# Moving most of the weight preparation of a two-layer graph network from setup to the head of the second edge pass

**Profile.** One profiled execution on the slowest core, in us unless ns is written; L12 is line 12 of the kernel. 1 busy time (PEld: TensorE's weight loads), 2 busy tenths in 40 slices (PEclk: granted clock), 3 DMA queues, 4 the chain that ended last, 5 costly groups with the idle time before them and its releaser, 6 DMA issues. The chain is left out here.

```text
span 3350.3 us, 71403 instructions
## 1 busy us (share of the span) xinstructions
PE 3049.2 (91%) x22455; PEld 2856.2 (85%) x22455; DVE 2253.5 (67%) x5385; ACT 1674.0 (50%) x2843; POOL 2234.1 (67%) x2266
## 2 busy tenths in 40 slices
PE   2777799979999999999999997887899999999997
PEld 2555799979999999999999997776799999999997
DVE  4878588846666666666666665565477777777776
ACT  0222233323333333333333333444588888888887
POOL 4776688757666666666666663443677777777774
PEclk7999899989999999999999999999899999999999
DMA  4777555557666666766666763555665556555553
GB/s 119 207 206 204 162 183 179 165 164 192 188 189 188 189 188 186 190 188 188 189 188 187 188 188 110 147 165 155 129 169 160 153 159 163 157 165 156 159 159 106
DMA packets 298987, 572.11 MB, mean 171 GB/s; under 512 B 94618, under 2 KB 172832, under 8 KB 298912
## 3 DMA queue, kind: packets, MB, share of 16 engines
q0 software_dynamic: 92512, 257.11, 33.2%
q1 hardware_dynamic: 124864, 147.06, 15.0%
q10 hardware_dynamic: 81536, 167.01, 13.5%
HBM read 403.50 MB, written 167.49 MB: 170 GB/s over the span
## 5 line engine op out<-in xcount | busy, mean ns | idle before, releaser
L875 ACT ACTIVATE d_hT_hi<-d_psH 128x512 fp32r<-128x512 f32 x392 | 234.4, 598 | 723.8 <-PE d_psH L153 723.8
L801 POOL DMA_INDIRECT d_pg<-p_tab,d_slot x392 | 401.1, 1023 | 204.5 <-issue 155.9
L1190 POOL DMA_INDIRECT f_ag<-agg_tab,f_slot x392 | 398.5, 1017 | 168.4 <-issue 154.2
L810 POOL DMA_INDIRECT d_qg<-q_tab,d_slot x392 | 407.9, 1040 | 119.5 <-issue 119.5
L150 PE MATMUL d_psZ<-w2r_hi,d_hT_hi 128*128 128x256 f32 x1568 | 394.0, 283 | 0.0
L151 PE MATMUL d_psZ<-w2r_lo,d_hT_hi 128*128 128x256 f32 x1568 | 393.7, 284 | 0.0
L904 DVE SCALAR_TENSOR_TENSOR d_hT_lo<-d_psH,d_hT_hi 128x512 fp32r<-128x512 f32 x392 | 270.1, 689 | 169.2 <-ACT d_hT_hi L875 169.1
L150 PE MATMUL d_psH<-d_xT_hi,w1r_hi 128*128 128x512 f32 x784 | 343.7, 438 | 0.0
L921 DVE TENSOR_TENSOR d_zs<-d_psZ,d_xb 128x512 f32<-128x512 f32 x196 | 135.6, 692 | 304.8 <-PE d_psZ L153 300.3
L151 PE MATMUL d_psH<-d_xT_lo,w1r_hi 128*128 128x512 f32 x784 | 309.8, 395 | 0.0
L151 PEld LDWEIGHTS d_psZ<-w2r_lo,d_hT_hi 128*128 128x128 f32 x1568 | 296.9, 189 | 8.1
(11 more groups left out here) (194 smaller groups left out, 9515.4 us busy)
## 6 DMA issues: line engine op xcount, KB each, us to landing
d_x<-in_x SPq DMA_DIRECT2D x98, 512.0 KB
x_tab<-d_x ACTq DMA_DIRECT2D x98, 512.0 KB, 4.1
f_x<-x_tab SPq DMA_DIRECT2D x98, 512.0 KB, 6.1
out_rows<-f_o ACTq DMA_DIRECT2D x98, 512.0 KB, 3.5
p_tab<-e_p ACTq DMA_DIRECT2D x49, 512.0 KB
e_line<-in_dst_line SPq DMA_DIRECT2D x144, 128.5 KB, 4.1
xT_tab<-e_xT ACTq DMA_DIRECT2D x49, 256.0 KB, 4.8
e_x<-xT_tab SPq DMA_DIRECT2D x49, 256.0 KB, 3.8
```

Of the source, the lines that this page charges most:

```text
L801: pool.indirect_dma_start(out=pg[u][:, j, :], out_offset=None, in_=p1_tab, in_offset=at(slot[u][:, j:j + 1]), bounds_check=bound, oob_is_e ...
L810: pool.indirect_dma_start(out=qg[u][:, j, :], out_offset=None, in_=q2_tab, in_offset=at(slot[u][:, j:j + 1]), bounds_check=bound, oob_is_e ...
L875: act.activation(hT[0][u][:, m, :], psH[m % 2][:], ACT.Relu).then_inc(h_hi, 1)
L1190: pool.indirect_dma_start(out=ag[u][:, j, :], out_offset=None, in_=agg_tab, in_offset=at(slot[u][:, j:j + 1]), bounds_check=bound, oob_is_ ...
```

**Timings so far.**

| what | before |
| --- | --- |
| median of three runs | 3354.41 us |
| profiled execution, its own time | 3352.05 us |
| profiled execution, its span | 3350.3 us |
| TensorE busy | 3049.2 us (91%) |
| VectorE busy | 2253.5 us (67%) |
| ScalarE busy | 1674.0 us (50%) |
| GpSimd busy | 2234.1 us (67%) |
| chain that ended last, TensorE's share | 25% |

**Computes.**

```python
# N = 50000 nodes, E = 12500 edges sorted by dst, D = 256, hidden 512, 64 edge features
def sage(h, Wl, b, Wr):
    agg = segment_sum(h[src], dst, N) * inv_deg[:, None]
    return agg @ Wl.T + b + h @ Wr.T

h = relu(sage(x, W1l, b1, W1r))
z = sage(h, W2l, b2, W2r)
x = layernorm(x + z)

polarity = clip(edge_attr[:, 0:1], 0, 1)
e = relu(edge_attr[:, 1:] @ W_e1.T + b_e1) @ W_e2.T + b_e2
edge_emb = (e * (polarity + 0.01)) @ W_le.T + b_le
aggr = segment_sum(relu(x[src] + edge_emb), dst, N)
h = (x + aggr) @ W_g1.T + b_g1
hn = (h - mean(h)) * rsqrt(var(h) + 1e-5) * ln_g + ln_b
out = layernorm(x + relu(hn) @ W_g2.T + b_g2)
```

**Change tried.** Setup keeps the index numbers, b_e2, W1l, b1 and b2, and VectorE splits only W1l there. All other weights are issued by SP after the tables, count on a semaphore of their own (`late.landed`) that setup does not wait for, and go to buffers that live through both first edge passes. The fold on TensorE and all other splits stand at the head of `edge1`, in front of its pipelines; TensorE waits there for the first four split steps (W1r and W2l).

```diff
+@dataclass
+class Late:
+    raw: dict
+    we2: object
+    ...
+    landed: object
+    n: int = 0
+
+def late_weights(nc, ctx, W):
+    sb, _, _, S = tools(nc, ctx, "l_")
+    return Late(raw={n: sb(n + "_raw", W[n][0].shape) for n in W if n not in ("wc", "w1l")},
+                we2=sb("we2_raw", (P, KD, D)), wle=sb("wle_raw", (P, KD, D)), be2_wide=sb("be2_wide", (P, KD, P)),
+                bg={n: sb(n + "_bg", (P, D)) for n in "uo"}, bg_hi=sb("bg_hi", (P, D), F32R), bg_lo=sb("bg_lo", (P, D)),
+                landed=S.sem("landed"))

 setup, SP:
+            def later(tile, src):
+                sp.dma_start(tile, src).then_inc(late.landed, 16)
+                late.n += 1
...
-            weight(raw["we1"][0:FE, 0, :], A["we1_t"])
-            weight(raw["we1"][FE:FE + 1, 0, :], A["be1"].unsqueeze(0))
-            for tile, src in ((we2, "we2"), (wle, "wle_t"), (raw["w1l"], "w1l_t"), (raw["w1r"], "w1r_t"),
-                              (raw["w2l"], "w2l_t"), (raw["w2r"], "w2r_t"), (raw["wg1"], "wg1_t"),
-                              (raw["wg2"], "wg2_t")):
-                weight(tile[:], A[src].rearrange("(k p) n -> p k n", p=P))
+            weight(w1l_raw[:], A["w1l_t"].rearrange("(k p) n -> p k n", p=P))
             for name in B:
                 weight(B[name][:], A[name].unsqueeze(0).to_broadcast((P, A[name].shape[0])))
-            (bg1, bg2, ln_g, ln_b and ble, as below)
...
             table(pol_tab, pol_t[0:NT, :])
+            later(late.raw["we1"][0:FE, 0, :], A["we1_t"])
+            later(late.raw["we1"][FE:FE + 1, 0, :], A["be1"].unsqueeze(0))
+            for tile, src in ((late.raw["w1r"], "w1r_t"), (late.raw["w2l"], "w2l_t"), (late.we2, "we2"),
+                              (late.wle, "wle_t"), (late.raw["w2r"], "w2r_t"), (late.raw["wg1"], "wg1_t"),
+                              (late.raw["wg2"], "wg2_t")):
+                later(tile[:], A[src].rearrange("(k p) n -> p k n", p=P))
+            for n, name in (("u", "bg1"), ("o", "bg2")):
+                later(late.bg[n][:], A[name].unsqueeze(0).to_broadcast((P, D)))
+            later(cols["ln_g"][:], A["ln_g"])
+            later(cols["ln_b"][:], A["ln_b"])
+            for c in range(KD):
+                later(cols["ble"][:, c:c + 1], A["ble"][c * P:(c + 1) * P].unsqueeze(1))
             sp.wait_ge(tables, 16 * n_tables[0])

 setup, VectorE:
             dve.wait_ge(w_in, 16 * n_w[0])
-            for name in raw:
...
+            hi, lo = W["w1l"]
+            done(dve.tensor_copy(hi[:], w1l_raw[:]))
+            done(dve.tensor_tensor(lo[:], w1l_raw[:], fl(hi[:]), ALU.subtract))

 edge1, TensorE (taken from setup):
+            pe.wait_ge(late.landed, 16 * late.n)
+            for m in range(KD):
+                for c in range(KD):
+                    pe.matmul(ps_wc[:, m * D:(m + 1) * D], late.we2[:, c, m * P:(m + 1) * P], late.wle[:, c, :],
+                              start=(c == 0), stop=(c == KD - 1))
+            for c in range(KD):
+                mm = pe.matmul(ps_bc[:, 0:D], late.be2_wide[:, c, :], late.wle[:, c, :], start=(c == 0),
+                               stop=(c == KD - 1))
+            mm.then_inc(folded, 1)
+            pe.wait_ge(split, 4)
             pipelined(pe, NB, [(turn_p, 1), (h, 1), (q, 4)])

 edge1, VectorE, ahead of its pipeline (taken from setup):
+            dve.wait_ge(late.landed, 16 * late.n)
+            for name in ("w1r", "w2l", "w2r", "wg1", "wg2", "we1"):
+                hi, lo = W[name]
+                done(dve.tensor_copy(hi[:], late.raw[name][:]))
+                done(dve.tensor_tensor(lo[:], late.raw[name][:], fl(hi[:]), ALU.subtract))
+            done(dve.tensor_tensor(ones2[:], ident[:, 0:1].to_broadcast((P, P)), ident[:, 1:2].to_broadcast((P, P)),
+                                   ALU.add))
+            for n in "uo":
+                done(dve.tensor_copy(late.bg_hi[:], late.bg[n][:]))
+                done(dve.tensor_tensor(late.bg_lo[:], late.bg[n][:], fl(late.bg_hi[:]), ALU.subtract))
+                done(dve.tensor_scalar(late.bg_lo[:], late.bg_lo[:], ident[:, 1:2], None, ALU.mult))
+                done(dve.scalar_tensor_tensor(out=bias2[n][:], in0=fl(late.bg_hi[:]), scalar=ident[:, 0:1],
+                                              in1=late.bg_lo[:], op0=ALU.mult, op1=ALU.add))
+            dve.wait_ge(folded, 1)
+            done(dve.tensor_copy(late.raw["bc"][FE:FE + 1, 0, :], ps_bc[FE:FE + 1, 0:D]))
+            (cast and subtraction of bc and of the folded wc)
```

More of the change, by code:

```diff
@@ L3 @@
 from contextlib import ExitStack
+from dataclasses import dataclass
 F32 = mybir.dt.float32
@@ L159, in turned @@
     return pe.matmul(ps, tile, ident, start=fresh, stop=closed, is_transpose=True, skip_group_check=True)
+@dataclass
+class Late:
+    raw: dict
+    we2: object
+    wle: object
+    be2_wide: object
+    bg: dict
+    bg_hi: object
+    bg_lo: object
+    landed: object
[6 more added lines that the diff above has]
+                landed=S.sem("landed"))
 def build_program(nc, A, out):
@@ L196, in build_program @@
             inv_deg = edges.enter_context(nc.sbuf_tensor("inv_deg", (P, NT), F32))
-            setup(nc, A, W, B, ones2, bias2, cols, ident, minus_half, idx_tab, pol_tab, slot_tab, p1_tab, q2_tab,
-                  agg_tab)
+            late = late_weights(nc, edges, W)
+            setup(nc, A, W, B, late, cols, ident, minus_half, idx_tab, pol_tab, slot_tab, p1_tab, q2_tab, agg_tab)
             edge0(nc, A, W, B, ident, idx_tab, inv_deg, slot_tab, xT_tab, p1_tab)
-            edge1(nc, A, W, B, ident, idx_tab, inv_deg, slot_tab, xT_tab, p1_tab, q2_tab)
+            edge1(nc, A, W, B, late, ones2, bias2, ident, idx_tab, inv_deg, slot_tab, xT_tab, p1_tab, q2_tab)
         dense1(nc, A, W, ident, minus_half, slot_tab, p1_tab, q2_tab, x1_tab)
@@ L203, in build_program, with setup @@
         dense2(nc, W, ones2, bias2, cols, ident, minus_half, slot_tab, x1_tab, agg_tab, out)
-def setup(nc, A, W, B, ones2, bias2, cols, ident, minus_half, idx_tab, pol_tab, slot_tab, p1_tab, q2_tab,
-          agg_tab):
+def setup(nc, A, W, B, late, cols, ident, minus_half, idx_tab, pol_tab, slot_tab, p1_tab, q2_tab, agg_tab):
     ctx = ExitStack()
@@ L215, in setup @@
         sem = S.sem
-        raw = {n: sb(n + "_raw", W[n][0].shape) for n in W if n != "wc"}
-        we2 = sb("we2_raw", (P, KD, D))
-        wle = sb("wle_raw", (P, KD, D))
+        w1l_raw = sb("w1l_raw", W["w1l"][0].shape)
         be2 = sb("be2_col", (P, KD))
-        be2_wide = sb("be2_wide", (P, KD, P))
         zeros = sb("zeros", (P, D))
@@ L234, in setup @@
         pol_t = sb("pol_t", (P, P))
-        bg = {n: sb(n + "_bg", (P, D)) for n in "uo"}
-        bg_hi = sb("bg_hi", (P, D), F32R)
-        bg_lo = sb("bg_lo", (P, D))
         no_slot = sb("no_slot", (P, NPAD // P), I32)
-        ps_wc = ps("ps_wc", KD * D)
-        ps_bc = ps("ps_bc")
         ps_pol = ps("ps_pol")
         w_in, small_in, const, tables = sem("w_in"), sem("small_in"), sem("const"), sem("tables")
-        folded, pol_ok, pol_turned, pol_kept, step, idx_ok = (sem(n) for n in (
-            "folded", "pol_ok", "pol_turned", "pol_kept", "step", "idx_ok"))
+        pol_ok, pol_turned, pol_kept, step, idx_ok = (sem(n) for n in (
+            "pol_ok", "pol_turned", "pol_kept", "step", "idx_ok"))
         n_small, n_w, n_tables = [0], [0], [0]
@@ L299, in _ @@
             pool.memset(pol[:], 0.0).then_inc(const, 1)
-            pool.memset(raw["bc"][:], 0.0).then_inc(const, 1)
+            pool.memset(late.raw["bc"][:], 0.0).then_inc(const, 1)
             pool.wait_ge(const, 6)
@@ L318, in _ @@
             for k in range(KD):
-                done(dve.tensor_scalar(be2_wide[:, k, :], zeros[:, 0:P], be2[:, k:k + 1], None, ALU.add))
+                done(dve.tensor_scalar(late.be2_wide[:, k, :], zeros[:, 0:P], be2[:, k:k + 1], None, ALU.add))
             done(dve.tensor_scalar(pol_c[:], pol_in[:], 0.0, 1.0, ALU.max, ALU.min))
@@ L357, in _ @@
             pe.transpose(ps_pol[:, 0:P], pol[:], ident[:]).then_inc(pol_turned, 1)
[L358 to L367, removed]
 def edge0(nc, A, W, B, ident, idx_tab, inv_deg, slot_tab, xT_tab, p1_tab):
@@ L551, in _, with edge1 @@
             pipelined(dve, NB, [(ranks, 1), (scan, 2), (inverse, 2), (lo, 3), (rows, 5)])
-def edge1(nc, A, W, B, ident, idx_tab, inv_deg, slot_tab, xT_tab, p1_tab, q2_tab):
+def edge1(nc, A, W, B, late, ones2, bias2, ident, idx_tab, inv_deg, slot_tab, xT_tab, p1_tab, q2_tab):
     ctx = ExitStack()
@@ L573, in edge1 @@
         ps_h = [ps("ps_h0", KH * BATCH), ps("ps_h1", KH * BATCH)] * (TURN[0] // 2)
+        ps_wc = ps("ps_wc", KD * D)
+        ps_bc = ps("ps_bc")
         ps_q = [ps("ps_q0"), ps("ps_q1")] * (TURN[0] // 2)
@@ L581, in edge1 @@
             "s_ok", "s_hi", "s_lo", "inv_ok", "q_ps", "q2_ok"))
+        folded, split = sem("folded"), sem("split")
         block = ctx.enter_context(nc.Block())
@@ L693, in _, with done @@
             dve.wait_ge(line_ok, 1)
```

(14 more changed lines are left out.)

**Forecast.** The prediction took setup, which nothing overlaps and VectorE ends, to delay the first edge pass. From 3354.4 us it took 19.4 for the earlier start, added 1.5 for index loads and 0.5 for VectorE: 3337.0 us, range 3328 to 3346.

**Effect.** About level: a run takes 0.47% less time than it did.

The changed kernel takes 3339.6 us (median of seven runs, 3333.09 to 3346.6), the kernel before 3355.3 us (median of seven, 3348.09 to 3359.18). The ratio is 0.9953, with a 95% interval of 0.9939 to 0.9968: faster by 15.7 us by the medians. The execution profiled after took 3339.6 us, with a span of 3337.8 us.

The account below looks back on a forecast made before the run.

Parts of the forecast that it names:

- Setup ends with SP instead of VectorE: End of setup: SP finishes issuing near 17.5 us, the first pass starts near 18.5, 19.4 us earlier.
- The first index loads stand behind the weights: Start of the first edge pass: index loads queue behind about 3.0 MB of weights still in flight; 1.5 us charged.
- The splits fit into the idle head of the second pass: Head of second pass: 15.4 us of VectorE splits finish before TensorE needs the low part, some 2 us to spare.
- The 0.5 us charged because VectorE would be behind: Second pass, after the moved splits: VectorE runs a little behind, costing 0.5 us.
- Everything later moves as a block: All that follows shifts by the same time; no further gain or loss was charged.

**Why the prediction was right.**

The forecast was 3337 us with a range of 3328 to 3346, faster by over 0.3% with a chance of 0.86. Measured were 3339.6 us, a ratio of 0.9953 (0.9939 to 0.9968). The main cause of the gain is that 15.4 us of splits left setup, where every engine waited for them, and went to the head of the second pass, where TensorE had nothing to do. With the fold and the splits put back into setup, and the new order of the transfers kept, the kernel took 3355.47 us, a ratio of 1.0005 (0.9995 to 1.0015) to the kernel before.

Step by step:

- **Setup ends with SP instead of VectorE.** Right; the term was too small. The prediction let SP issue until 17.5 us, as before, and the first pass start 19.4 us earlier. SP was done at 15.70 us and the pass started 21.2 us earlier. The two transfers of W_g1 and W_g2 held SP for 2.62 us before and 1.05 us after the change. This scatters: in three traces of the new setup the pass started at 16.68, 16.68 and 18.06 us, in three of the old one at 37.86, 38.94 and 38.39.
- **The first index loads stand behind the weights.** Right in kind: charged 1.5 us, measured 2.6 us (5.34 us to the first gather instead of 2.73; in two more traces it took 4.50 and 6.05). With setup waiting until the weights had landed, the load took 2.75 us again, but the pass started 4.75 us later; that kernel took 3340.62 us, ratio 0.9955 (0.9941 to 0.997). So letting the weights land beside the first pass is worth nothing that the times can show; not doing the splits in setup is.
- **The splits fit into the idle head of the second pass.** Right, but with less room than the forecast's 2 us. TensorE's first product followed its transposes by 1.59 us, by 1.62 before, so nothing waited for a split; the low part of x was done less than a microsecond ahead. Nine more splits at that place, about 13 us, made TensorE wait 12.62 us and brought the ratio to 0.998 (0.9969 to 0.9991), some 9 us over the changed kernel. The 0.5 us charged because VectorE would be behind came near by luck. From the fourth batch on ScalarE takes TensorE's results 14.15 us earlier than before, where the pass itself started 14.55 us earlier, which is 0.4 us lost; but VectorE was not behind: it stood idle for 6.31 us before the third low part of x. What TensorE waited for was gathered rows, 1.01 and 1.95 us in the first four batches after the change and 1.05 us before, and this used up a lead of 1.9 us with which its first transposes had come. Over the whole pass such a charge cannot be seen: it took 352.55, 353.27 and 349.83 us in three traces of the kernel before, 353.82 and 349.72 us in two of the changed kernel.
- **"Everything later moves as a block."** This step failed in one place, the first pass. Behind the second pass it held: from there to the end all eight traces took 2655.2 to 2657.2 us. But from the first gather of the first pass to the start of the second pass 301.0, 301.2 and 301.9 us went by in three traces of the kernel before, and 305.0 and 309.2 us in two of the changed kernel. The forecast had no term for this. With the start 1.8 us better, the load 1.1 us worse and the first pass 4.0 us longer, the forecast's 3337.0 us becomes 3340.3 us, beside 3339.6 us measured. That this comes so near is partly luck. Between the two profiled executions 18.6 us are won before the first gather, and 4.0 us in the first pass, 1.3 us in the second and 0.8 us behind it are lost: 12.5 us, which is their difference (3352.05 less 3339.6). The medians differ by 15.7 us, since the profiled execution of the kernel before was 3.3 us below its median.

Why the first pass became longer stays open. It is not the weights in flight: with none in flight the stretch took 306.0 us. Other buffer addresses are not excluded: with the late buffers in place but the splits in setup it took 303.5 us, in one trace, above the three of the kernel before and below the four others (304.6 to 309.2). And over the 240 us that begin 20 us after the first gather the DMA engines were busy 0.75 to 0.77 of the time at 199 to 202 GB/s in three traces of the kernel before, but 0.78 to 0.81 at 197 to 199 GB/s in all five with the late buffers, this one included. Whether that lengthens the pass is not shown. GpSimd sets the pace of the pass, with issues of gathers and scatters back to back, 0.3 us apart; the time from the first to the last issue does not separate the kernels (276.8 to 281.2 us with the splits in setup, 278.1 to 282.0 without). What follows the last issue took 21.4 to 24.2 us in the one group and 23.0, 25.6, 26.5 and 28.2 us in the other. No run tells what lengthens it. Part may be scatter, which reaches 4.2 us between two traces of one kernel.

At the head of the second pass the slot gather that GpSimd issued at 332.45 us took 1.58 us across a cast of 0.43 us, but the one at 331.13 us took only 1.01 us though a cast of 0.69 us began just after it; without casts, before the change, the first four took 1.00 to 1.10 us. The Trainium skill says in "SBUF — State Buffer", section "SBUF: two separate sides", that while VectorE runs a two-port operation, which an fp32 copy within SBUF triggers, GpSimd is locked out and cannot write the descriptors of a transfer it issues. The trace agrees in part at most: a gather at 343.52 us took 1.51 us beside a subtraction and a comparison, without any cast, and no run shows whether these casts, from f32 to fp32r, count as such copies. The first transposes of the pass were not delayed: they came 15.6 us after its start, 17.5 before.

**What to carry to other kernels.**

Preparation that only a later stage needs can leave a stage where all engines wait for it, if some later place has an idle engine for just as long; count that room against the first operand the busy engine will ask for, not against an engine's average share. Here 15.4 us fitted with under 1 us to spare, and 13 us more cost 9 us though VectorE is idle for a third of the span. A stage that starts earlier need not last as long as it did: compare its length, in more than one trace of each kernel, before the gain at its start is booked in full.

**What the runs showed of the hardware.**

The clock column and the durations can disagree. The kernel before ran its fold in setup and stood at a granted clock of 0.50, that is 1.2 of 2.4 GHz, at the start of the first pass; after the change, with one transpose in setup, the same stretch reads 1.00. With the splits and the fold put back into setup it reads 0.50 again. Windows of the kernel before and of the kernel after:

```profile
37.00:57.00 20.00, 2.66 (x10) 1.86 (x10) 6.53 (x14) 2.48 (x3) 12.97 (x12) 0.50 0.42 92
```

```profile
17.00:37.00 20.00, 2.66 (x10) 1.86 (x10) 5.12 (x13) 2.19 (x3) 11.88 (x11) 1.00 0.50 109
```

Yet the first four transposes took the same time in both timelines, before and then after:

```profile
45.50 1.11 PE L159 MATMUL e_ps_x<-ident,e_xs 128*128 128x128 f32 x4 [21.43 <-DMA e_xs<-in_x,e_idx]
```

```profile
26.64 1.12 PE L160 MATMUL e_ps_x<-ident,e_xs 128*128 128x128 f32 x4 [20.15 <-DMA e_xs<-in_x,e_idx]
```

The busy time of the ten matmuls in the two windows, 2.66 us, is equal too. Later in the first pass of the kernel before, at 308.53 us and after an idle time of 2.62 us, four such transposes took 0.66 us. The value 1.00 there speaks of no faster matmuls, so the clock is no reason for the difference between the two kernels in that stretch.
